# A recurrent kernel's launch, written anew

**Profile.** One profiled execution on the slowest core, in us unless ns is written; L12 is line 12 of the kernel. 1 busy time (PEld: TensorE's weight loads), 2 busy tenths in 40 slices (PEclk: granted clock), 3 DMA queues, 4 the chain that ended last, 5 costly groups with the idle time before them and its releaser, 6 DMA issues.

```text
span 945.5 us, 55467 instructions
## 1 busy us (share of the span) xinstructions
PE 890.9 (94%) x23877; PEld 860.2 (91%) x23877; DVE 883.7 (93%) x2371; ACT 682.4 (72%) x1674; POOL 361.6 (38%) x505
## 2 busy tenths in 40 slices
PE   2879999999999999999999999999999999999773
PEld 1769999999999999999999999999999999999673
DVE  7779999999999999999999999999999999999997
ACT  4767777777777777777777777777777777766653
POOL 0013444344344434434433443443344344433331
PEclk9989999999999999999999999999999999999999
DMA  9201111110111111011101101111000000000000
GB/s 351 70 17 32 38 32 32 37 32 27 37 33 35 28 37 32 26 38 32 37 27 37 32 26 37 32 32 37 20 21 26 26 15 26 27 21 20 26 15 13
DMA packets 29332, 35.81 MB, mean 38 GB/s; under 512 B 3616, under 2 KB 27936, under 8 KB 28960
## 3 DMA queue, kind: packets, MB, share of 16 engines
q1 hardware_dynamic: 29088, 32.27, 10.6%
HBM read 23.87 MB, written 8.39 MB: 34 GB/s over the span
## 4 chain that ended last, share of the span: by engine, by line
PE 88%; DVE 5%; ACT 3%; issue 3%; DMA 1%; SPq 0%; POOL 0%; POOLq 0%; DVEq 0%; ACTq 0%
PE ps_rk L338 35%; PE ps_gi L392 25%; PE ps_rz L338 18%; PE ps_n L338 9%; DVE wih_sizes L749 1%; DMA gi<-wih_in 1%; DVE ps_own L874 0%; ACT whh_hi L568 0%; DVE q L682 0%; ACT ps_act L556 0%; ACT th_hi L560 0%; DVE whh_lo L682 0%; DVE ps_own L685 0%; DVE ps_own L682 0%; PE ps_gi L416 0%
## 5 line engine op out<-in xcount | busy, mean ns | idle before, releaser
L556 ACT ACTIVATE ps_act<-q 128x256 f32<-128x256 f32 x256 | 98.8, 386 | 157.7 <-DVE q L682 156.9
L392 PE MATMUL ps_gi<-xs_hi,wih_hi 128*128 128x256 f16 x728 | 198.6, 273 | 0.2 <-issue 0.2
L392 PE MATMUL ps_gi<-xs_lo,wih_hi 128*128 128x256 f16 x728 | 198.5, 273 | 0.0
L392 PE MATMUL ps_gi<-xs_hi,wih_lo 128*128 128x256 f16 x728 | 198.5, 273 | 0.0
L338 PE MATMUL ps_rk<-th_hi,cpl_lo 128*128 128x64 f16 x4096 | 161.3, 193 | 23.3 <-ACT th_hi L560 23.2
L338 PEld LDWEIGHTS ps_rk<-th_hi,cpl_lo 128*128 128x128 f16 x4096 | 144.1, 98 | 27.1 <-issue 23.7
L338 PE MATMUL ps_rk<-th_lo,cpl_hi 128*128 128x64 f16 x4096 | 161.6, 193 | 0.0
L338 PE MATMUL ps_rk<-th_hi,cpl_hi 128*128 128x64 f16 x4096 | 161.5, 193 | 0.0
L338 PEld LDWEIGHTS ps_rk<-th_hi,cpl_hi 128*128 128x128 f16 x4096 | 137.1, 98 | 0.0
L338 PEld LDWEIGHTS ps_rk<-th_lo,cpl_hi 128*128 128x128 f16 x4096 | 137.1, 98 | 0.0
L682 DVE SCALAR_TENSOR_TENSOR th_lo<-ps_act,th_hi 128x256 f16<-128x256 f32 x256 | 108.1, 422 | 22.9 <-ACT ps_act L564 22.0
(11 more groups left out here) (174 smaller groups left out, 2043.3 us busy)
## 6 DMA issues: line engine op xcount, KB each, us to landing
ring<-x_in SPq DMA_DIRECT2D x64, 128.0 KB, 2.4
out<-ring SPq DMA_DIRECT2D x64, 128.0 KB, 1.8
xs_raw<-x_in SPq DMA_DIRECT2D x60, 128.0 KB, 2.4
gi<-wih_in SPq DMA_DIRECT2D x4, 768.0 KB, 7.3
whh_raw<-whh_in SPq DMA_DIRECT2D x4, 768.0 KB, 9.4
cpl_raw<-cpl_in SPq DMA_DIRECT2D x1, 1024.0 KB, 13.6
q<-cond_in SPq DMA_DIRECT2D x1, 128.0 KB, 6.3
h<-cond_in SPq DMA_DIRECT2D x1, 128.0 KB, 6.7
```

Of the source, the lines that this page charges most:

```text
L392: last = nc.tensor.matmul(ps[:, 0:CHUNK * B].rearrange("p (j b) -> p j b", j=CHUNK), w[:, k, m * P:(m + 1) * P], v[:, :, k, :], start=(r = ...
L556: nc.scalar.activation(th, q[:, s, :], ACT.Tanh).then_inc(th_ready, 1)
```

**Old kernel.**

| | before |
|---|---|
| median of 3 runs | 949.73 us |
| lowest, highest | 947.96, 950.25 us |
| profiled execution | 947.28 us |
| its span | 945.5 us |
| TensorE busy | 890.9 us (94%), 23877 matmuls |
| VectorE busy | 883.7 us (93%) |
| ScalarE busy | 682.4 us (72%) |
| share of TensorE in the chain that ended last | 88% |

**Computes.**

```python
def cell(h, x):                      # 64 steps, batch 64, width 512
    gi = x @ W_ih + b_ih             # 512 x 1536
    gh = h @ W_hh + b_hh
    i_r, i_z, i_n = split(gi, 3); h_r, h_z, h_n = split(gh, 3)
    r = sigmoid(i_r + h_r); z = sigmoid(i_z + h_z)
    n = tanh(i_n + r * h_n)
    return (1 - z) * n + z * h

def derivative(q, p, drive):
    dq = q - q**3 / 3 - p + drive + tanh(q) @ coupling.T + bias
    dp = EPSILON * (q + ALPHA - BETA * p)
    return dq, dp
# each step: four derivatives (RK4), q and p clipped to +-20
# x = x + gru(x, cond); out = x + rk4(cond, cond, drive=x)
```

**Modification.** The loads are reordered (`cond` into q first, the second chunk's x last). The first tanh, its high part and the square are made at the start, and VectorE makes their low part and cube early. TensorE gets matmuls on zeros: one at the start, whose result clears the bank `ps_rz`, and six after each sum of a W_ih block's sizes; eight more follow the first cell's gates. The results of the latter two kinds are not used. The first round takes seven pieces at once instead of six, two of them in the halves of the bank `ps_rz`, and goes through blocks and parts in a new order; the other five pieces follow one by one. VectorE stores four pieces of the first chunk (0, 1, 8, 11) and ScalarE the other eight. The first cell's gates go block by block rather than part by part. The size of the coupling is summed before the stores, the sizes of six later x are taken in step 0, and on VectorE the splits of the coupling's low parts are placed elsewhere among the first cell's operations.

```diff
+    BY_DVE = 4
...
+        half_rz = [ps_rz[:, 0:KB], ps_rz[:, KB:2 * KB]]
+        start_places = [ps_rk[0][:, 0:KB], ps_rk[1][:, 0:KB], ps_gi[0][:, 0:KB], ps_gi[1][:, 0:KB]] + half_rz + [ps_n[:, 0:KB]]
+        start_places = start_places + start_places[0:4] + start_places[0:1]
+        FIRST_ROUND = 7
...
         wih_loaded = [sem(f"wih_loaded{k}") for k in range(K)]
         whh_loaded = [sem(f"whh_loaded{k}") for k in range(K)]
         cpl_loaded = sem("cpl_loaded")
...
+            sp.dma_start(q[:, 0, :], cond_in).then_inc(cond_loaded, 16)
             for u in range(SLOTS):
                 sp.dma_start(ring[:, u, :], x_in[u, :, :]).then_inc(x_loaded[u], 16)
             for k in range(K):
...
-            for u in range(SLOTS, 2 * SLOTS):
-                sp.dma_start(xs_raw[:, x_slot(u), :], x_in[u, :, :]).then_inc(xs_loaded[x_slot(u)], 16)
...
-            sp.dma_start(q[:, 0, :], cond_in).then_inc(cond_loaded, 16)
-            sp.dma_start(h[:, :], cond_in).then_inc(cond_loaded, 16)
+            sp.dma_start(h[:, :], cond_in).then_inc(h_loaded, 16)
...
-            for u in range(2 * SLOTS, SLOTS + X_SLOTS):
+            for u in range(SLOTS, SLOTS + X_SLOTS):
                 sp.dma_start(xs_raw[:, x_slot(u), :], x_in[u, :, :]).then_inc(xs_loaded[x_slot(u)], 16)
...
+            def keep_busy(ps, operand, count):
+
+                for _ in range(count):
+                    nc.tensor.matmul(ps, operand[:, 0:P], operand, start=True, stop=True)
...
+            pe.wait_ge(zeros_ready, 1)
+            keep_busy(ps_rz[:, :], zeros, 1)
...
+            wih_sum = size_sums[:, T // CHUNK:T // CHUNK + 1]
             for k in range(K):
-                for part in range(3):
-                    if part == 0:
-                        pe.wait_ge(wih_hi_ready, k + 1)
-                    if part == 2:
-                        pe.wait_ge(wih_lo_ready, k + 1)
-                    w, v = (wih_lo if part == 2 else wih_hi), (xs_lo[0] if part == 1 else xs_hi[0])
-                    for m, ps in enumerate(start_banks):
-                        last = nc.tensor.matmul(ps[:, 0:CHUNK * B].rearrange("p (j b) -> p j b", j=CHUNK),
+                pe.wait_ge(wih_size_ready, k + 1)
+                mm = nc.tensor.matmul(wih_sum, ones[:, :], wih_sizes[:, k:k + 1], start=False, stop=(k == K - 1),
+                                      skip_group_check=True)
+                if k == K - 1:
+                    mm.then_inc(size_summed, 1)
+                keep_busy(ps_gi[0][:, :], zeros, 6)
+
+            def first_round(k, part):
+                if part == 0:
+                    pe.wait_ge(wih_hi_ready, k + 1)
+                if part == 2:
+                    pe.wait_ge(wih_lo_ready, k + 1)
+                w, v = (wih_lo if part == 2 else wih_hi), (xs_lo[0] if part == 1 else xs_hi[0])
+                for m in range(FIRST_ROUND):
+                    in_rz = 4 <= m < 6
+                    last = nc.tensor.matmul(start_places[m].rearrange("p (j b) -> p j b", j=CHUNK),
+                                            w[:, k, m * P:(m + 1) * P], v[:, :, k, :],
+                                            start=(k == 0 and part == 0 and not in_rz), stop=(k == K - 1 and part == 2),
+                                            skip_group_check=in_rz)
+                    if k == K - 1 and part == 2:
+                        last.then_inc(gi_summed, 1)
...
+            def second_round(m):
...
+                last.then_inc(gi_summed, 1)
+
+            def first_gates(k, w, v, last):
+                for m in range(M3):
+                    ps, col = (ps_rz, m) if m < 2 * K else (ps_n, m - 2 * K)
+                    mm = nc.tensor.matmul(ps[:, col * B:(col + 1) * B], w[:, k, m * P:(m + 1) * P],
+                                          v[:, k * B:(k + 1) * B], start=False, stop=last, skip_group_check=True)
+                    if last and m in (2 * K - 1, M3 - 1):
+                        mm.then_inc(rz_summed if m < 2 * K else n_summed, 1)
...
+            pe.wait_ge(xs_hi_ready, CHUNK)
+            first_round(0, 0)
+            pe.wait_ge(xs_lo_ready, CHUNK)
+            first_round(0, 1)
+            first_round(1, 0)
+            first_round(1, 1)
+            first_round(0, 2)
+            first_round(2, 0)
+            first_round(2, 1)
+            first_round(1, 2)
+            first_round(3, 0)
+            first_round(3, 1)
+            first_round(2, 2)
+            first_round(3, 2)
+
+            pe.wait_ge(gi_first_ready, 1)
+            second_round(7)
+            pe.wait_ge(gi_first_ready, 2)
+            second_round(8)
+            pe.wait_ge(gi_ready, 1)
+            second_round(9)
+            pe.wait_ge(gi_ready, 2)
+            second_round(10)
...
+            pe.wait_ge(gi_ready, 6)
+            second_round(11)
...
-            for part, w, v in ((0, whh_hi, h_hi), (1, whh_hi, h_lo), (2, whh_lo, h_hi)):
-                for k in range(K):
-                    if part == 0:
-                        pe.wait_ge(whh_hi_ready, k + 1)
-                    if part == 2:
-                        pe.wait_ge(whh_lo_ready, k + 1)
-                    for m in range(M3):
-                        ps, col = (ps_rz, m) if m < 2 * K else (ps_n, m - 2 * K)
...
+            for k in range(K):
+                pe.wait_ge(whh_hi_ready, k + 1)
+                first_gates(k, whh_hi, h_hi, False)
+                first_gates(k, whh_hi, h_lo, False)
+                if k > 0:
+                    pe.wait_ge(whh_lo_ready, k)
+                    first_gates(k - 1, whh_lo, h_hi, False)
+            pe.wait_ge(whh_lo_ready, K)
+            first_gates(K - 1, whh_lo, h_hi, True)
+            pe.wait_ge(gi_ready, 7)
+            keep_busy(ps_gi[0][:, :], whh_hi[:, 0, 0:512], 8)
             pe.wait_ge(xs_hi_ready, 2 * CHUNK)
             pe.wait_ge(xs_lo_ready, 2 * CHUNK)
...
+
+                act.wait_ge(gi_summed, 6 if g == 4 else g + 1)
...
-                act.wait_ge(gi_ready, M3 * (u // CHUNK) + 2 * K)
-                act.wait_ge(rz_ready, u) if not (u == 0) else act.wait_ge(rz_marked, 1)
+                if u < CHUNK:
+                    act.wait_ge(gi_ready, 6)
+                    act.wait_ge(gi_first_ready, 2)
+                else:
+                    act.wait_ge(gi_ready, stored_pieces(M3 * (u // CHUNK) + 2 * K))
+                wait(act, rz_ready, u)
...
+            act.wait_ge(cond_loaded, 16)
+            tanh(0, 0)
+            tanh_hi(0, 0)
+            square(0, 0)
...
             for k in range(2, K):
                 act.wait_ge(whh_loaded[k], 16)
                 sum_sizes(whh_mags[:, k:k + 1], whh_raw[:, k * 1536:(k + 1) * 1536], whh_lo[:, k, :])
+            act.wait_ge(cpl_loaded, 16)
+            sum_sizes(mags[:, MAG_CPL:MAG_CPL + 1], cpl_raw[:, :], cpl_lo[:, :, :].rearrange("p k n -> p (k n)"))
             act.wait_ge(gi_bias_ready, 2)
...
-            for g in range(8):
-                store_gi(g)
...
-            act.wait_ge(cond_loaded, 32)
-            act.wait_ge(gi_ready, 8)
-            tanh(0, 0)
-            tanh_hi(0, 0)
-            square(0, 0)
-            store_gi(8)
+            store_gi(2)
+            store_gi(3)
             act.wait_ge(whh_scaling, 8)
             split_whh_hi(0)
             split_whh_hi(1)
+            for g in range(4, 8):
+                store_gi(g)
             seed_rz(0)
             act.wait_ge(n_bias_ready, 1)
             seed_n(0)
             split_whh_hi(2)
             split_whh_hi(3)
+            store_gi(9)
+            store_gi(10)
             for u in range(CHUNK, 2 * CHUNK):
                 split_x_hi(u)
-            store_gi(9)
-            act.wait_ge(cpl_loaded, 16)
-            sum_sizes(mags[:, MAG_CPL:MAG_CPL + 1], cpl_raw[:, :], cpl_lo[:, :, :].rearrange("p k n -> p (k n)"))
-            store_gi(10)
-            store_gi(11)
             act.wait_ge(consts_ready, 2)
             act.wait_ge(half_ready, 1)
-            keep_b(0)
+            gate_rz(0)
+            seed_rz(1)
             act.wait_ge(cpl_scaling, 4)
             split_cpl_hi(0)
+            gate_n(0)
+            seed_n(1)
             split_cpl_hi(1)
-            gate_rz(0)
             split_cpl_hi(2)
-            gate_n(0)
-            store_gi(12)
-            seed_rz(1)
+            split_h_hi(0)
             split_cpl_hi(3)
-            seed_n(1)
-            split_h_hi(0)
+            keep_b(0)
             seed_e1(0)
             scale_e1(0)
-            store_gi(13)
+            store_gi(M3)
+            store_gi(M3 + 1)
...
+            dve.wait_ge(cond_loaded, 16)
+            largest(mags[:, MAG_COND:MAG_COND + 1], q[:, 0, :], max_steps)
+            nc.vector.tensor_scalar(b_state[:, :], q[:, 0, :], BETA, -ALPHA, op0=ALU.mult, op1=ALU.add).then_inc(consts_ready, 1)
...
-            for k in range(K):
...
-                if k < 2:
...
+            def store_first(g):
+                dve.wait_ge(gi_summed, g + 1)
+                dve.wait_ge(gi_bias_ready, 2)
```

(108 more changed lines are left out.)

43 lines of the change are left out of this document (9 added, 34 removed).

**After the run.** New time over old: 0.9933, so faster.

| | before | after |
|---|---|---|
| median | 948.91 us (5 runs) | 942.66 us (5 runs) |
| lowest, highest | 947.19, 950.25 us | 940.72, 944.38 us |
| span of the profiled execution | 945.5 us | 939.7 us |
| start of step 0's four pieces | 65.24 us | 59.49 us |
| from there to the end | 880.26 us | 880.21 us |

The ratio of after to before is 0.9933, with a 95% interval of 0.9912 to 0.9953: 6.25 us less by the medians. The median of 942.66 us lies inside the range that was given (940.2 to 946.6 us), 0.2 us from the 942.9 us that were forecast.

What follows compares the result with a forecast made beforehand. TensorE's pace bounds the loop from about 65 us, so only its start moves: 7.9 us earlier, about 0.5 us given back, 7.4 us left, 0.6 us off, giving 949.7 - 6.8 = 942.9 us; 8 in 10 between 940.2 and 946.6.

Steps and rivals of the forecast that it cites:

- The order that was laid out: Launch before the loop: the same durations placed in the new order, with the first coupling at 51 us, 7.9 us earlier.
- strongest way to the other side: Launch and loop: low-clock matmuls delay W_ih's size sum 2 us, first gates double, loop step 0.1 us slower; 951 us.
- The other two parts of it: Clock low again at the first gates, which doubles them; and the loop settling 0.1 us a step slower.
- The giving back: Second coupling: six sizes (2.04 us) now stand ahead of its low part and cost about 0.5 us there.
- The margin: Launch total: 0.6 us taken off the gain of about 7.4 us for order effects between engines that could not be seen.

**Why the prediction was right.**

**The loop was left alone, and the start of the loop was the whole gain.** The forecast took the launch's end as the only thing that moves. From step 0's four projected pieces to the end the profiles took 880.26 us before and 880.21 us after; the pieces started at 65.24 us and then at 59.49 us.

**The main cause is the order of work on ScalarE and VectorE ahead of the loop.** From the start of W_ih's scale to those pieces the launch took 48.59 us and now takes 41.53 us, 7.1 us less. The new figure repeats within 0.1 us in kernels whose edits do not touch it; the old one came out at 48.52 us in a second profile. Parts of it, each undone by itself and read from one profile: with the coupling's size summed late this stretch was 2.06 us longer, with the first tanh late 1.52 us, without the 32 filler matmuls (matmuls without use, which keep TensorE busy) 1.32 us, with all stores on ScalarE 0.25 us, with the first gates in the old order 0.00 us. Together 5.15 us, of which 3.8 us are the order and the sharing of work on ScalarE and VectorE; the other 1.9 us were not taken apart by runs. Since the parts depend on each other, their sum is only a guide. One candidate is that ScalarE begins to split W_hh after two stores instead of eight; it was forecast but had no run of its own.

The traces show another candidate, which the forecast did not name as a gain: TensorE's rate at the end of the launch. Before, TensorE stood idle for 6.27 us ahead of the second cell's gates, the mean granted clock from 55 to 60 us was 0.64, and the 64 gate matmuls took 51 ns each. So the first coupling started 1.45 us after VectorE's last low part of it was ready (59.05 against 57.60 us). After, the idle time was 0.91 us, the granted clock 1.00 and the pace 29 ns, and the coupling started 0.06 us behind that low part. At 29 ns each the gates before would have ended at 57.6 us (an estimate: 55.77 us and 64 times 29 ns), so that some 1.4 of the 7.1 us are TensorE's rate, which rose where the new order had shortened the idle time. No run separates it. The forecast held it without naming it, since it counted from the coupling's start at 59.05 us.

**The order that was laid out held, with one offset.** The forecast put W_ih's low parts at 28 us, the start of W_hh's splits at 29.5, their end at 38.2, the last low part at 41, the coupling's scales at 42.5, the first cell at 47.5 and the first coupling at 51 us. Measured: 29.5, 31.1, 40.0, 42.6, 44.3, 49.0 and 52.6 us. Each mark is 1.5 to 1.8 us late. Of this 1.3 us are a late begin of the whole row: W_ih's scale started at 17.96 us, where before it had 16.65 us. The rest, 0.2 to 0.5 us, is what the laying out itself was off by.

**The term that was missed is the front of the launch.** The forecast priced no delay of W_ih. Loading cond ahead of everything delays it: with only that line moved in the kernel before, the first size started at 8.45 us (7.59 and 7.22 without it), and the scale at 17.51 us (16.65 and 16.27). Chance adds to it: with the new order of loads the first size started anywhere from 8.42 to 9.76 us, and in the profile after at 9.65 us. The filler matmuls can add to it too. They held back the sum of the sizes by 0.87 us in a run whose only edit held W_hh's loads back, by 0.68 us in one with a size of W_hh moved to ScalarE, and by 0.06 us in the profile after. That was the first part of the forecast's strongest way to the other side, at under half of its 2 us. The other two parts of it did not come: the first cell's gate matmuls took 29 ns each, not double, and the loop stayed equal.

**The giving back was right.** Six sizes of x now stand ahead of the second coupling's low part, and were priced at 0.5 us there. The second coupling took 1.57 us before (63.67 to 65.24 us) and 2.11 us after (57.38 to 59.49 us), 0.54 us more. From the first coupling's start to the pieces it is 0.73 us more (6.92 instead of 6.19 us), of which 0.2 us come ahead of the second coupling.

**Why the total fits.** 7.4 us were forecast and 0.6 us taken off for what could not be seen, so 6.8 us. The profiles give 5.75 us, 1.65 us under the 7.4 us: 1.3 us for the late begin, 0.1 us for the rest up to the first coupling, and 0.2 us behind it. The margin covered less than half of the late begin. The medians give 6.25 us, 0.55 us under the forecast; and the kernel before had its median at 948.91 us beside the kernel after, 0.8 us under the 949.7 us that the forecast started from. The two nearly cancel, so that the close hit at 942.66 us for 942.9 us is partly luck, as single runs spread by 3.7 us.

**What to carry to other kernels.**

In a launch that several engines share, write down each engine's order, lay the measured durations into it, and look for work that can go where an engine still waits for loads: the first tanh, done while W_ih was coming, was worth 1.5 us. Taking work off the fuller engine gave nothing (0.08 us the wrong way) until its order was changed to fill the waits that this made; then the first coupling came 0.9 us earlier. Two sizes taken out of the second coupling's way gave 0.5 us more. Look at the pace of TensorE behind a long idle time as well: here, by an estimate from the traces, some 1.4 us of the gain came with an idle time of 0.91 instead of 6.27 us.

And judge parts of a launch by a stretch between two marks in the trace, which repeated here within 0.1 us, rather than by the total, which did not within 3 us. Look at marks in between, too: in the two profiles of the kernel before, both ends agreed, while the middle lay 1.1 us apart.

**What was not expected of the hardware.**

The spread of the total comes from the tail of the program. The loop took 879.6 to 885.5 us for the same instructions. From step 0's pieces to the end of the last piece in the loop all fourteen profiles took 803.4 to 804.0 us; from there to the end they took 76.1 to 81.5 us. The time follows the granted clock of the run: in the kernel with W_hh's loads held back, 939.79 us at a mean clock of 1.000 and 943.83 us at 0.996. The windows show where. Each line has the window in us, its length, the busy time of TensorE's matmuls, its weight loads, VectorE, ScalarE and GpSimd with counts, the granted clock, the share of the DMA engines and GB/s. First the kernel after, then the kernel with a size of W_hh moved to ScalarE:

```profile
700.00:800.00 100.00, 100.00 (x2744) 97.16 (x2741) 95.03 (x257) 75.57 (x189) 42.05 (x58) 1.00 0.07 22
...
900.00:935.00 35.00, 20.75 (x663) 19.91 (x663) 31.64 (x86) 16.16 (x45) 9.96 (x14) 1.00 0.03 10
```

```profile
700.00:800.00 100.00, 100.00 (x2744) 97.14 (x2741) 94.89 (x257) 75.73 (x190) 41.68 (x58) 1.00 0.07 22
...
900.00:935.00 35.00, 23.18 (x612) 22.42 (x609) 29.59 (x79) 15.04 (x41) 9.96 (x14) 0.79 0.03 10
```

In the last steps there are no pieces and no gates left between the couplings, TensorE is busy for only 20.75 of 35 us, and in some executions the granted clock falls there, to a mean of 0.79 against 1.00, while in the full loop it is 1.00 in both. Fillers in that tail might hold it; this was not tried.

The loads vary too: W_ih's first size started between 8.42 and 9.76 us in the ten kernels of this study that share the new launch's first loads.
